# P of a fused attention kernel turned by DMA, with a new order of work and the cross query read by ACT

**Profiler page.** How to read it: one execution, slowest core, us unless ns; L and a number is a source line. 1 busy time by engine, 2 the same in 40 slices (tenths; PEclk the granted TensorE clock), 3 DMA queues, 4 the chain that set the end, 5 groups by cost and what they waited for, 6 DMA issues and landing times.

```text
span 1147.9 us, 22622 instructions
## 1 busy us (share of the span) xinstructions
PE 1046.3 (91%) x7648; PEld 752.4 (66%) x7648; DVE 908.3 (79%) x1779; ACT 766.8 (67%) x2442; POOL 697.4 (61%) x533
## 2 busy tenths in 40 slices
PE   1557999999999999999999999999999999999998
PEld 1345677776776777677677767777776555555554
DVE  8898899998998999899899989989998683332332
ACT  3365878877887888788788878878887543222222
POOL 4676778677676857776686677768674242222222
PEclk9777899999999999999999999999999999999999
DMA  9321000000000000000000000000002110000000
GB/s 257 95 73 38 1 2 1 1 1 1 0 0 1 0 0 0 1 0 0 1 0 0 0 1 0 0 1 0 0 19 67 55 52 20 1 19 0 1 17 19
DMA packets 17409, 21.45 MB, mean 19 GB/s; under 512 B 1360, under 2 KB 15024, under 8 KB 17344
## 3 DMA queue, kind: packets, MB, share of 16 engines
q1 hardware_dynamic: 13232, 18.67, 5.1%
q0 software_dynamic: 4112, 2.10, 1.3%
HBM read 20.76 MB, written 2.10 MB: 20 GB/s over the span
## 4 chain that ended last, share of the span: by engine, by line
DVE 51%; issue 19%; PE 12%; ACT 12%; POOL 4%; DVEq 0%; DMA 0%; ACTq 0%; POOLq 0%
DVE yb L1044 8%; DVE nmx L987 8%; DVE pT L996 6%; DVE ss L1019 5%; POOL pT L1396 4%; ACT raw L689 4%; DVE var L1030 3%; DVE ss L1028 3%; ACT prob L730 3%; ACT yb L748 2%; DVE qT L1013 2%; DVE zq L904 2%; ACT sq L688 2%; PE S L338 2%; DVE yb L1041 2%
## 5 line engine op out<-in xcount | busy, mean ns | idle before, releaser
L1306 POOL TENSOR_TENSOR rstd<-var,mhalf 128x8 f32<-128x8 f32 (+1 forms) x128 | 174.4, 1362 | 204.9 <-DVE var L1023 200.8
L301 PE MATMUL A<-w_hi,xq 128*128 128x256 f16 (+1 forms) x1024 | 185.4, 250 | 41.3 <-ACT raw L689 22.2
L1358 POOL TENSOR_TENSOR raw<-raw,rstd 128x1024 f32<-128x1024 f32 (+1 forms) x128 | 185.0, 1445 | 10.0
L730 ACT ACTIVATE prob<-S,nmx 128x256 f32<-128x256 f32 x256 | 119.0, 470 | 105.6 <-DVE nmx L987 105.5
L302 PE MATMUL A<-w_lo,xq 128*128 128x256 f16 (+1 forms) x1024 | 182.0, 250 | 0.0
L1396 POOL TENSOR_TENSOR pT<-zq,pT 128x512 f16<-128x512 f32 (+1 forms) x56 | 65.3, 1167 | 174.4 <-ACT pT L834 164.4
L301 PEld LDWEIGHTS A<-w_hi,xq 128*128 128x128 f16 x1024 | 101.5, 99 | 65.0 <-issue 38.0
L839 ACT ACTIVATE qT<-A 128x512 f32<-128x512 f32 (+1 forms) x56 | 33.4, 596 | 147.6 <-PE A L295 147.6
L1346 POOL TENSOR_TENSOR prob<-prob,rl 128x1024 f32<-128x1024 f32 x64 | 121.2, 1894 | 16.4 <-DVE rl L1036 16.4
L328 PE MATMUL S<-kT,qT 128*128 128x256 f32 x512 | 124.9, 388 | 1.0 <-ACT kT L710 1.0
L987 DVE TENSOR_REDUCE nmx<-S 128x2 f32<-128x512 f32 (+1 forms) x192 | 113.8, 593 | 9.6 <-PE S L338 9.6
(11 more groups left out here) (186 smaller groups left out, 2823.8 us busy)
## 6 DMA issues: line engine op xcount, KB each, us to landing
stage<-wallT SPq DMA_DIRECT2D x8, 1024.0 KB, 4.8
wp<-wpT POOLq DMA_DIRECT2D x1, 2048.0 KB, 31.1
out<-v_lo SPq DMA_DIRECT2D x8, 256.0 KB, 2.2
xs<-x SPq DMA_DIRECT2D x1, 1792.0 KB, 21.5
sq<-w2s SPq DMA_DIRECT2D x7, 128.0 KB, 3.0
sq<-w1T SPq DMA_DIRECT2D x3, 256.0 KB, 2.8
sq<-w3T SPq DMA_DIRECT2D x3, 256.0 KB, 3.1
raw<-w1T SPq DMA_DIRECT2D x3, 256.0 KB, 2.8
```

Of the source, the lines that this page charges most:

```text
L301: nc.tensor.matmul(o, l, w_hi[:, c, col:col + n], start=(c == 0), stop=False)
L730: last = nc.scalar.activation(prob[:, p, j, :], o[:, t * S:(t + 1) * S], ACT.Exp, bias=nmx[:, p, j:j + 1], accum_out=lsum[:, p, j:j + 1])
L1306: return nc.gpsimd.tensor_tensor(dst, src, mhalf[:, 0:n], ALU.pow)
L1358: nc.gpsimd.tensor_tensor(raw[:, p, u, :], raw[:, p, u, :], rstd[:, p, u].rearrange("p (u o) -> p u o", o=1).to_broadcast([P, w, D]), ALU. ...
```

**Starting point.**

| what | value |
|---|---|
| time, median of 3 | 1148.11 us (1146.75 to 1148.22) |
| the profiled execution | 1149.74 us, span 1147.9 us |
| PE busy | 1046.3 us (91%) |
| PE weight loads busy | 752.4 us (66%) |
| DVE busy | 908.3 us (79%) |
| ACT busy | 766.8 us (67%) |
| POOL busy | 697.4 us (61%) |
| chain that ended last | DVE 51%, issue 19%, PE 12%, ACT 12%, POOL 4% |

**Computes.**

```python
def _div_clamp_fp8(x, scale):
    y = jnp.clip(x / scale, -448.0, 448.0)
    return _fp8_roundtrip(y.astype(bfloat16))
...
def _gqa(q, k, v):
    scores = jnp.einsum('bsghd,btgd->bghst', q, k) / np.sqrt(d)
    p = jax.nn.softmax(scores, axis=-1)
    return jnp.einsum('bghst,btgd->bsghd', p, v)
...
# B, S, SC, H, NH, G, D = 8, 256, 64, 256, 16, 8, 128; hpg = 2
ln_out = _ln(hidden_states, ln_w, ln_b)
q  = _ln(_fp8_linear(ln_out, wq, wq_scale, q_in_scale), qln_w, qln_b)
k  = _ln(_fp8_linear(ln_out, wk, wk_scale, k_in_scale), kln_w, kln_b)
v  = _fp8_linear(ln_out, wv, wv_scale, v_in_scale)
core = _gqa(q, k, v)
qx = _ln(_fp8_linear(ln_out, wqx, wqx_scale, qx_in_scale), qxln_w, qxln_b)
kx, vx = split(cond @ w_kv_x.T);  kx = _ln(kx, kxln_w, kxln_b)
xout = _gqa(qx, kx, vx)
catq = _div_clamp_fp8(concat([core, xout]), proj_smooth)
attn = (catq @ wproj.T) * (proj_in_scale * proj_w_scale)
...
x = x + tanh(g_xattn) * attn(_layernorm(x), ctx)
x = x + tanh(g_ffn) * moe(_layernorm(x))   # 8 experts, top 2, plus a shared expert
```

**Patch.** P is normalised in place as before. ACT then writes its high fp16 half and DVE its low half from SBUF into one buffer `psrc` (128 x 2560 fp16, the self part blocked by key half, the cross part in hi/lo pairs), and one DMA per step, issued by SP, turns all of it into `pT`. PE's transposes of P are gone. The cross product with V goes to bank T1 as two matmuls in place of six; its low V half is multiplied with the high half of P, its high V half with both at once. The cross key and value projection moves from bank A1 to T0. The transposed cross query is read out of T0 by ACT instead of DVE. On every engine the reads, squares, roots, clipping and rounding are put in a new order, in smaller pieces with semaphores of their own.

```diff
...
         kT = sb("kT", [P, 2, KT], F32)
-        prob = sb("prob", [P, 2, HPG * ST, S], F32)
-        probx = sb("probx", [P, 2, HPG * ST, SC], F32)
+        prob = sb("prob", [P, 2, ST, PJ, P], F32)
+        probx = sb("probx", [P, 2, PJ, SC], F32)
...
         rl = sb("rl", [P, 2, 8], F32)
-        pT = sb("pT", [P, 2, 5, HPG * S], F16)
+        psrc = sb("psrc", [P, 2, PCOLS], F16)
+        pT = sb("pT", [P, 2, PCOLS // P, P], F16)
         v_hi = sb("v_hi", [P, G, ST, D], F16)
         v_lo = sb("v_lo", [P, G, ST, D], F16)
...
             sp.dma_start(vec[:, :], vecs).then_inc(ld_vec, 16)
             sp.dma_start(scl[:, :], scal.to_broadcast([P, 8])).then_inc(ld_vec, 16)
             sp.dma_start(idt[:, :], ident).then_inc(ld_vec, 16)
+
+            def flip(n):
+
+                p = n % 2
+                done(sp, d_pl, n); done(sp, d_plx, n)
+                done(sp, mm_xo, n - 2)
+                sp.dma_start_transpose(pT[:, p, :, :], psrc[:, p, :]).then_inc(ld_pT[p], 16)
+
...
                 def project_x(n):
                     if isinstance(n, int) and n == 0:
                         pe.wait_ge(ctx_lo_done, 1)
-                    done(pe, a_q1, n)
+                    done(pe, a_qxT, n - 1)
                     for c in range(HC):
                         wh, wl = (w[:, c, wcol + WKX:wcol + WV] for w in (w_hi, w_lo))
                         ch, cl = (cols(x_, b * 2 * SC, 2 * SC)[:, c, :] for x_ in (ctx_hi, ctx_lo))
-                        last = split3(A1[:, 0:2 * D], ch, cl, wh, wl, start=(c == 0), stop=(c == HC - 1))
+                        last = split3(T0[:, 0:2 * D], ch, cl, wh, wl, start=(c == 0), stop=(c == HC - 1))
                     last.then_inc(mm_x, 1)
 
                 def transpose_q(n, p, k):
                     o, s = (T1, mm_qT) if k == 0 else (T0, mm_qxT)
+                    done(pe, g_uq, n)
                     if k == 0:
-                        done(pe, g_uq, n)
-                        done(pe, d_p1, n - 3)
+                        done(pe, a_xo, n - 4)
                     else:
-                        done(pe, d_px, n - 3)
+                        done(pe, a_x, n); done(pe, d_vx, n)
                     for h in range(HPG):
                         for t in range(ST):
                             last = nc.tensor.transpose(o[:, h * S + t * P:h * S + (t + 1) * P],
...
-                def transpose_p(n, p, k):
-                    o, s = (T0, mm_p0) if k == 0 else (T1, mm_p1)
-                    if k == 0:
-                        done(pe, g_norm, n)
-                        if live(n + 2):
-                            done(pe, d_qxT, n + 2)
-                        else:
-                            done(pe, d_px, n - 1)
-                    elif live(n + 2):
-                        done(pe, a_kT, n + 2)
...
-                def transpose_px(n, p):
-                    done(pe, d_p0, n)
-                    for h in range(HPG):
-                        both = probx[:, p, h * ST:(h + 1) * ST, :].rearrange("p t c -> p (t c)")
-                        last = nc.tensor.transpose(T0[:, h * P:(h + 1) * P], both, idt[:, :])
-                    last.then_inc(mm_px, 1)
-
                 def pv_core(n, p, vg):
-                    done(pe, d_p0, n); done(pe, d_p1, n)
-                    done(pe, a_xo, n - 1)
+                    pe.wait_ge(ld_pT[p], (b * (G // 2) + (g - 4) // 2 + 1) * 16)
+                    done(pe, a_core, n - 1)
...
-                        last = split3(VB[:, :], v_hi[:, vg, t, :], v_lo[:, vg, t, :], pT[:, p, t, :], pT[:, p, ST + t, :],
+                        hi, lo = (pT[:, p, k * 2 * PJ + t * PJ:k * 2 * PJ + (t + 1) * PJ, :].rearrange("p j s -> p (j s)")
+                                  for k in range(2))
+                        last = split3(VB[:, :], v_hi[:, vg, t, :], v_lo[:, vg, t, :], hi, lo,
                                       start=(t == 0), stop=(t == ST - 1))
...
-                def pv_cross(n, p, vg, t):
-
-                    if t == 0:
-                        done(pe, d_px, n)
-                        done(pe, a_core, n)
+                def pv_cross(n, p, vg):
+                    if live(n + 3):
+                        done(pe, a_kT, n + 3)
                     else:
-                        done(pe, mm_xo_half, n)
-                    r = slice(t * SC, (t + 1) * SC)
-                    o = VB[:, :].rearrange("p (h t s) -> p h t s", h=HPG, t=ST)[:, :, t, :]
-                    hi, lo = (pT[r, p, 4, i * HPG * P:(i + 1) * HPG * P] for i in range(2))
-                    split3(o, vx_hi[r, vg, :], vx_lo[r, vg, :], hi, lo).then_inc((mm_xo_half, mm_xo)[t], 1)
+                        done(pe, a_xo, n - 1)
+                    both = pT[:, p, PX0:PX0 + PJ, :].rearrange("p j s -> p (j s)")
+                    nc.tensor.matmul(T1[:, :], vx_hi[:, vg, :], both, start=True, stop=False)
+                    nc.tensor.matmul(T1[:, :], vx_lo[0:SC, vg, :], both[0:SC], start=False, stop=True).then_inc(mm_xo, 1)
 
...
+                    project_out(n0 - 5, par(5), group(5))
+                    if g == 0: scores_cross(n0 - 1, par(1))
                     if g <= C0 + 1: ffn_up(0, g)
                     return
 
-
                 if live(n0): project_q(n0, 0)
-                if live(n0 - 5): pv_cross(n0 - 5, par(5), (g - 5) % G, 1)
-                if live(n0 - 1): transpose_q(n0 - 1, par(1), 0)
                 if live(n0 - 1): transpose_q(n0 - 1, par(1), 1)
                 if live(n0): project_q(n0, 1)
+                if live(n0 - 1): transpose_q(n0 - 1, par(1), 0)
+                if live(n0): project_x(n0)
                 if live(n0): project_kv(n0)
-                if live(n0 - 3): transpose_p(n0 - 3, par(3), 0)
-                if live(n0): project_x(n0)
+                if live(n0 - 2): scores_cross(n0 - 2, par(2))
                 if live(n0 - 1): transpose_k(n0 - 1, par(1))
-                if live(n0 - 2): scores_cross(n0 - 2, par(2))
-                if live(n0 - 4): pv_core(n0 - 4, par(4), (g - 4) % G)
-                if live(n0 - 3): transpose_p(n0 - 3, par(3), 1)
-                if live(n0 - 3): transpose_px(n0 - 3, par(3))
-                if g == FRONT_G and live(n0):
-                    done(pe, d_vx, n0)
+                if live(n0 - 4): pv_core(n0 - 4, par(4), group(4))
+                if g == FRONT_G:
+                    done(pe, a_q1, n0)
                     done(pe, fr_z2, b + 1)
                     transpose_tokens(z, fr_T)
-                if g == TAIL_G and live(n0) and live(b - 1, B):
-                    done(pe, d_vx, n0)
+                if g == TAIL_G and live(b - 1, B):
+                    done(pe, a_q1, n0)
                     done(pe, ta_z, b - 1)
                     transpose_tokens(zf, ta_T)
-                for h in range(HPG):
-                    if live(n0 - 1): scores_self(n0 - 1, par(1), h)
+                if live(n0 - 1): scores_self(n0 - 1, par(1), 0)
+                if live(n0 - 4): pv_cross(n0 - 4, par(4), group(4))
+                if live(n0 - 1): scores_self(n0 - 1, par(1), 1)
                 if isinstance(n0, int) and n0 == LAGS:
                     pe.wait_ge(ld_wp, 16)
-                if live(n0 - LAGS): project_out(n0 - LAGS, par(LAGS), (g - LAGS) % G)
-                if live(n0 - 4): pv_cross(n0 - 4, par(4), (g - 4) % G, 0)
+                if live(n0 - 5): project_out(n0 - 5, par(5), group(5))
             pe.wait_ge(ld_vec, 48)
             done(pe, fr_z2, 0)
             transpose_tokens(z, fr_T)
...
+                def read_qx(n, p):
+                    done(act, mm_qxT, n)
+                    done(act, mm_sx, n - 2)
+                    nc.scalar.activation(qT[:, p, 1, :, :].rearrange("p h s -> p (h s)"), T0[:, :], ACT.Identity, bias=qmap[:, 3:4],
+                                         scale=qmap[:, 2:3]).then_inc(a_qxT, 1)
...
+                def turned(n, p, lag):
+                    if live(n - 2):
+                        act.wait_ge(ld_pT[p], half(lag) * 16)
+
+                def high_px(n, p, lag):
+                    done(act, g_normx, n)
+                    turned(n, p, lag)
+                    nc.scalar.activation(pair(p)[:, :, 0, :], probx[:, p, :, :], ACT.Copy, scale=PSCALE).then_inc(a_phx, 1)
+
+                def high_p(n, p, lag):
+                    done(act, g_norm, n)
+                    turned(n, p, lag)
+                    nc.scalar.activation(psrc[:, p, 0:PSELF], prob[:, p, :, :, :].rearrange("p k j s -> p (k j s)"), ACT.Copy,
+                                         scale=PSCALE).then_inc(a_ph, 1)
+
...
                 def scale_out(n, p, k, og):
-                    s, r = ((mm_core, a_core), (mm_xo, a_xo))[k]
+                    o, s, r = ((VB, mm_core, a_core), (T1, mm_xo, a_xo))[k]
                     done(act, s, n)
-                    if k == 0:
-                        done(act, mm_out, n - 2)
+                    done(act, mm_out, n - 2)
                     for h in range(HPG):
```

(144 more changed lines are left out.)

277 lines of the change are left out of this document (130 added, 147 removed).

**Outcome.** The edit saved 4.4% of the run time.

The changed kernel takes 1096.97 us (median of 4 runs, 1094.58 to 1098.21), against 1147.53 us before: ratio 0.9557, 95% interval 0.9538 to 0.9576, so 4.4% faster. The profiled execution took 1096.15 us, with a span of 1094.2 us.

The account below looks back on a forecast made before the run. It took PE and DVE to share the limit before and ACT's 11.3 us queue after; one microsecond less over 56 steps, less drain, gives about 50 us, so 1098 us from 1147.53, range 1050 to 1195.

Parts of the forecast that it names:

- The longest queue at DVE's 91% fill gives the step: Repeated attention stage: ACT's queue, longest after the change at 11.3 us, with 91% fill gives 12.4 us a step.
- The length of a step: Repeated attention stage before the change: eight steps take 107.2 us, 13.4 us each; the change takes one microsecond off each.
- The removed and added work: Per attention step: PE loses about 2.5 us and falls to 10.3, DVE falls to 11.1, ACT rises to 11.3 us.
- Which engine limits afterwards: Attention step after the change: ACT's queue is longest at 11.3 us, against DVE 11.1 and PE 10.3.
- The stretches: The 56 steps after the first batch give about 50 us, allowing for longer drain; the part behind 893 us stays.
- The turning DMA: In each attention step the 640 KB turn of P takes an estimated 5 to 9 us, hidden by the step of lag.

**Why the prediction was right, and which steps missed.**

The forecast was 1098 us, in a range of 1050 to 1195 us, and 1096.97 us were measured. The nearness is partly luck, since misses cancelled.

**The main cause.** The change took three limits off the step at once: PE's turns of P, part of DVE's load, and the old place of clip, round and widening of the output, which lay behind the cross maxima on DVE and ahead of PE's output projection. Taken alone in the kernel before, less PE work (7 of 10 turns of P left out) gave 0.1%, less DVE work (the low halves of P cut to 32 columns) 1.0%, both 1.6%, and the three rounding operations moved to an earlier place 1.4%. All together gave 4.9% (1147 to 1090.75 us), and the change 4.4%. Over the 55 steps after the first batch they gave 49.0 us, the change 48.1 us. That these two are so near is partly chance: the changed kernel pays there for a lower clock (12.6 us) and for the read on ACT, so other parts of it must gain as much, and which ones is open. The order of DVE's list was as much a part of the gain as the work removed.

**"The longest queue at DVE's 91% fill gives the step": the step that failed.** It took ACT's 11.3 us, the longest queue after the change, over the 91% to which DVE was full before, and so a step of 12.4 us. A fill ratio doesn't carry over to another kernel. With PE and DVE both lighter but the old order, inner steps stayed at about 12.25 us, because a chain through cross scores, maxima, variances, clip and a 2.0 us round closed once in each step. The change puts every engine's list in a new order, and the prediction gave that no term. It had seen that DVE's operations can wait for POOL, by a 3-element operation of 570 ns on average. That average hides two cases: 0.16 us in most steps, and 1.8 us in the two of a batch in which it met POOL's scaling of the queries. In the others the 1024-wide round met it, 2.00 us where 0.43 us is its own time. With the rounding moved ahead in the kernel before, the 3-element operation took that wait over (1.67 us with the lighter queues); in the changed kernel neither has it.

**The length of a step.** It took a window of 107.2 us for eight steps, 13.4 us each, where 8.4 steps lay in it. By the starts of one operation per step a batch takes 101.9 us, 12.7 us a step, so all its busy times per step were 5% too high: PE 12.1 us, DVE 11.6 us, ACT 10.3 us are right. It forecast 1.0 us less per step; 0.9 us came.

**The removed and added work.** For DVE it counted 1.1 us less per step. Measured over the 55 steps after the first batch, DVE went from 636.65 to 531.42 us, 1.9 us a step. The counted operations by their mean times give 0.9 us; the rest is mostly less waiting for POOL, as the round fell from 1.60 to 0.42 us on average. For PE it counted 2.5 us less, and 1.3 us came off (667.41 to 596.39 us). Eight turns of P start 0.11 us apart in the trace, about 0.9 us, where it took 1.2 us, the busy time of the group, which overlaps that of the matmuls beside it; how the rest of the 2.5 us was reached is not told. PE's busy time is also longer by the lower clock of some steps, about 0.2 us a step. For ACT it counted 0.4 us more and 0.5 us came (568.05 to 596.69 us). The low halves from SBUF took 1.22 and 0.42 us, as estimated, and never waited for POOL. The read of the cross query on ACT was estimated at 0.6 us and took 0.81 us.

**Which engine limits afterwards.** It said that ACT's list becomes the longest. It is: ACT is busy 53.9 of 56.1 us in five inner steps, PE 52.4 us. Giving the cross query back to DVE brought 1069.55 us, so this one read costs the change 27 us. But the gain came at the loop's ends, where the last step of a batch and the first of the next fell from 27.5 to 20.7 us together, and not in the inner steps. The prediction had neither the stall of ACT there nor the lower clock behind it.

**The stretches.** It expected about 50 us from the 56 steps after the first batch, nothing from the first batch and about nothing at the end. The traces show 48.1 us, 16.4 us, and a loss of 10.7 us. The gain of the first batch has no run of its own; the moved rounding with lighter PE and DVE queues gained 4 us there in the kernel before, so about 12 us of it belong to other parts of the change. The loss at the end is read from the trace. SyncE's queue now holds the last two turning DMAs ahead of the expert weights of the third unit. From the timeline of the changed kernel, SyncE's DMA issues and ACT's wait:

```profile
837.09 2.98 SPq L256 DMA_TRANSPOSE pT<-psrc  x1
840.12 0.58 SPq L274 DMA_DIRECT2D sq<-w1T  x1
...
845.23 1.67 ACT L655 ACTIVATE w_hi<-sq 128x512 f16<-128x512 f32 x3 [6.74 <-DMA sq<-w2s]
```

The weights are issued at 840 us, and ACT idles 6.7 us for them. Between 840 and 860 us PE is busy 9.9 of 20 us. That this order of the queue makes the whole loss is not shown; another order was not tried.

**The turning DMA.** The estimate of 5 to 9 us, hidden by the lag, held: 4.9 us to landing for 640 KB in 20 blocks of 128x128. PE waited for it in the whole kernel 5.9 us at most, in 3 places. The Trainium skill, page "VectorE: DVE Perf Modes", section "The three transpose paths", has 1309 ns for one 128x128 block by this path. Twenty of them in a row would be 26 us by that page's figure, an estimate, over twice a step; the trace has all 20 landed after 4.9 us, and that decides.

**What to carry to other kernels.**

When a pipelined step is pinned, look for the chain that closes once per step before counting queues: take load away from each suspect in turn, and if the step's length doesn't move, the limit is a link of the chain or a second limit just beside it. Compare step by step and look at PE's granted clock too: less work on PE had shortened inner steps, and a lower clock in three other steps hid it. Look at the minimum and the median of an operation; a median of 2.00 us over a minimum of 0.43 us is a wait. When you move that operation, look which one has the wait afterwards: here a 3-element operation took it over, and the gain came from what left the chain. Measure the period by the starts of one operation per step, not by a round window. When work moves to another engine, ask which queue it makes the longest, here ACT's, and look at the loop's end as well as at the inner steps.

**What the runs showed of the hardware.**

Three things were not expected. First, the issue of the turning DMA keeps SyncE's queue for 3.05 us each time (2.98 to 3.13 us), where a plain load keeps it for 0.4 to 0.6 us; behind it, other loads wait.

Second, in the changed kernel every batch from the second on pays at the loop's end. Its timeline there:

```profile
520.71 1.89 POOL L1394 TENSOR_TENSOR prob<-prob,rl 128x1024 f32<-128x1024 f32 x1
523.21 0.84 ACT L774 ACTIVATE yb<-T,rsm 128x256 bf16<-128x256 f32 x2 [3.08 <-issue]
524.10 1.12 PE L393 MATMUL T<-idt,raw 128*128 128x128 f32 x4 [2.70 <-ACT yb L774]
525.34 0.81 DVE L1044 TENSOR_SCALAR qT<-T,qmap 128x512 f32<-128x512 f32 x1 [5.85 <-PE T L393]
```

ACT stands still for 3.1 us with no wait that the profile shows, and PE and DVE wait behind it, since the turned query's bank is now freed by ACT's first operation of the iteration. The step is 14.0 to 14.3 us, against 10.3 to 11.9 us inside the batch. The kernel before has a stall of this kind too, 1.8 us, and its last step of a batch takes 14.5 to 14.7 us. With the cross query read by DVE again the changed kernel's stall is gone and the step takes 10.5 us. ACT's stall is 18.5 us over the six loop ends in the changed kernel. What holds ACT there, and why the shorter list frees it, is open.

Third, PE's granted clock fell after such gaps. The windows of three steps in the changed kernel: the first step of the second batch, which follows the unrolled first batch and not a loop end, the first step of a later batch and the one after it.

```profile
147.49:158.70 11.21, 10.49 (x85) 8.07 (x83) 8.67 (x22) 10.62 (x36) 8.70 (x8) 1.00 0.32 60
621.80:635.30 13.50, 12.77 (x85) 10.19 (x84) 10.38 (x23) 10.86 (x36) 9.49 (x8) 0.83 0.26 49
635.30:646.40 11.10, 10.38 (x84) 7.97 (x82) 8.77 (x23) 10.61 (x36) 10.37 (x9) 1.00 0.32 60
```

The granted clock is 0.83 in the second of them, so part of it ran at 1.2 in place of 2.4 GHz, and the step takes 13.5 us where the same work took 11.2 us at 1.00. Six steps of this kind (0.83 to 0.88) cost 12.6 us in all. Ahead of them PE was busy about 10.4 to 11.2 of 14.0 to 14.3 us; ahead of the step that kept its clock, 12.3 of 14.0 us. In the kernel before, PE was busy 97.1 of 101.9 us in a batch, and the clock stayed at 1.00; with 7 of its 10 turns of P left out it fell to 0.77 in the first step of every second batch.
